# Two of eight parts of a depthwise convolution moved to TensorE as products with diagonal matrices, and every engine's order rewritten, in a decoder layer on 8 cores

## The chip, the cores and the metric

One Trainium2 chip, 8 cores (two dies of four). Each core gets 4 of the 32 batches and the same weights, and no core waits for another. The time is that of the slowest core in microseconds, as a median over runs of the program.

## What is computed

The reference is one layer with three parts, each closed by a residual and a layer norm. Batch 32, 128 tokens, width 256:

```
x = layernorm(x + attention(x))              # 16 query heads, 4 key heads of 64, rotary
x = layernorm(x + cross_attention(x, ctx))   # 16 heads of 16, additive mask
x = layernorm(x + ffn(x))

def ffn(x):                                  # hidden width 1024
    h = bit_linear(x, w1)                    # ternary weights, tokens rounded to 8 bits
    h = depthwise_conv1d(h, conv_w, conv_b)  # 3 taps along the tokens, one filter per channel
    return bit_linear(silu(h), w2)
```

`bit_linear` scales each token by its largest absolute value, rounds it, and takes the product with weights rounded to -1, 0 or 1.

## The kernel before, in words

A core holds everything in SBUF and works on its batches 0 to 3 one by one. Prefixes name the parts: `a_` self attention, `b_` cross attention, `c_` FFN. In each part an engine has a small function for one step of one batch (`b_scores(b)`), which waits for its semaphores, issues, and counts one up. Below these functions each engine has its own list of calls, written out by hand, in which the parts of different batches are interleaved. An engine works off its list strictly in order. So there are four orders (GpSimd, called POOL, from L540; ScalarE, ACT, from L781; VectorE, DVE, from L1160; TensorE, PE, from L1669), plus SyncE's list of loads and stores (SP, from L326). On TensorE a step can have further waits, given as pairs in its call, which tell when a bank of PSUM is free. The eight banks are given to the steps in the tables of L49 to L75.

The FFN of batch c (L28 to L36) has two parts i of 512 hidden channels, four chunks of 128 channels on the partitions each. Its steps are:

- TensorE turns the rounded tokens (`c_transpose_in`, L1623), ACT and DVE split them in a high and a low half (L730, L1089), and `c_project_up` (L1633) makes 16 fp16 products into one bank: channels on the partitions, tokens along the row.
- The convolution: `c_centre` (L734) takes the centre tap and the bias, four ACT instructions of 128x128 from PSUM to `y`. `c_left_tap` and `c_right_tap` (L1103, L1108) add the two others, four DVE instructions of 128x127 each (`c_taps`, L1095).
- `c_turn_h` (L1645) turns the result to tokens on the partitions, by four TensorE transposes. ACT applies SiLU to the bank (`c_silu`, L750), DVE takes the largest value per token (`c_hidden_max`, L1112, and the scale from L1116), POOL or DVE rounds (`c_round_hidden`, L386), TensorE turns back (`c_turn_q`, L1652), ACT copies to fp16 (`c_quantised`, L761), and `c_project_down` (L1659) makes 8 products of 256 columns.
- Then DVE adds the residual and takes the moments (L1135 to L1153), POOL makes the reciprocal deviation (L448), ACT normalises (`c_layernorm`, L755), SP stores.

The two parts of the lists that matter most for what follows are the start, where DVE sets the matrix of ones (L913) with which TensorE makes twelve products ahead of its first real one (`warm`, L1401), and where weights arrive in pieces of 256 columns that ACT and DVE split in two halves (L625, L925); and the stretch from `b_scores(3)` to `c_turn_h(3, 1)` on TensorE, in which the end of the cross attention and the FFN of all batches are mixed. There POOL's `b_rsd` and `b_norm_bias` (L487, L536) feed ACT's `b_layernorm` (L776), and `c_round_x` and `c_dequant_x` (L490, L509) feed `c_transpose_in`.

Of the kernel before, what the change touches and what calls it, by code (L numbers as in the profile page):

```python
# [6 lines left out]
B, S, D = 32 // CORES, 128, 256  # L7
# [3 lines left out]
P = 128  # L11
# [33 lines left out]
ROUND_VECTOR = tuple((c, i) for c in range(4) for i in range(2))[5:]  # L45
MASK_PE = 4


K_PROJ = (7, 6)  # L49
Q_PROJ = ((3, 5), (2, 7), (1, 2), (6, 1))  # L50
A_V = (7, 5)
TABLES_T = 2
MASK_T = 0
A_S = ((3, 0, 7, 4), (6, 5, 2, 1), (4, 6, 0, 7), (6, 3, 4, 5))
A_MAXT = (5, 4, 5, 1)
A_W = ((0, 3), (1, 2), (0, 2), (1, 5))
A_SUM = (3, 1, 7, 5)
A_SPR = ((3, 4), (1, 3), (6, 2), (1, 5))
A_WO = (3, 2, 2, 3)
A_X1T = (1, 7, 0, 1)  # L60
B_K = (5, 2)
B_V = (6, 7)
B_Q = (4, 7, 0, 7)
B_S = ((3, 0, 4, 6), (1, 5, 7, 2), (4, 0, 6, 3), (5, 4, 0, 2))
B_MAXT = (7, 4, 2, 6)
B_W = (4, 2, 1, 0)
B_RT = (6, 5, 1, 4)
B_OT = (5, 5, 1, 4)
B_WO = (1, 7, 3, 4)
C_X = (6, 6, 6, 0)  # L70
C_UP = ((7, 1), (6, 3), (6, 4), (5, 2))
C_TH = ((2, 5), (1, 5), (3, 3), (4, 1))
C_TQ = ((1, 4), (7, 6), (4, 3), (1, 7))
C_DOWN = (7, 5, 0, 1)
W_TOTAL = 2  # L75
# [13 lines left out]
def decoder_layer(nc, x, x_t, ctx_t, mask, w_qkv, w_o, bo, xwq, xwk, xwv, xwo, xbq, xbk, xbv, xbo,  # L89
# [5 lines left out]
    with ctx:  # L95
# [3 lines left out]
        def sem(name):  # L99
# [67 lines left out]
        x2 = x1  # L167
        nbb = sb("nbb", [B, 1])
# [50 lines left out]
                "res", "st", "mv", "ve", "rstd", "nb", "out"))  # L219
        stored = sem("stored")  # L220
# [15 lines left out]
        ROUND_DONE = places(ROUND_VECTOR, c_rounded, ROUND_POOL, c_prounded)  # L236
        SILU_DONE = places((), None, SILU_SCALAR, c_sact)
# [157 lines left out]
        def _(pool):  # L395
# [143 lines left out]

            constants()  # L540
            spread_picks()
            spread_tables()
            b_context_high(0)
            b_context_low(0)
            a_sum(1, 0)
            a_sum(1, 1)
            a_sum(3, 0)
            b_context_high(1)
            a_sum(3, 1)
            b_context_low(1)  # L550
            head_picks()
            a_sum(4, 0)
            a_sum(4, 1)
            a_xbias(0)
            a_xbias(1)
            a_xbias(2)
            a_xbias(3)
            a_sum(5, 0)
            a_sum(5, 1)
            a_out_low(0, 0)  # L560
            a_out_low(0, 1)
            a_rsd(0)
            a_layernorm(0)
            x1_bias(0)
            a_out_low(1, 0)
            a_out_low(1, 1)
            a_rsd(1)
            a_layernorm(1)
            ternary_clamp(0)
            x1_bias(1)  # L570
            a_out_low(2, 0)
            a_out_low(2, 1)
            a_out_low(3, 0)
            a_out_low(3, 1)
            a_rsd(2)
            a_layernorm(2)
            x1_bias(2)
            ternary_clamp(1)
            a_rsd(3)
# [1264 lines left out]
```

## Time and profile before

| | |
|---|---|
| median of 3 runs | 160.09 us (159.85 to 160.12) |
| the profiled execution, its own time | 158.82 us |
| its span, first to last instruction (core 1, the slowest) | 157.0 us |
| spans of the 8 cores | 140.6 to 157.0 us |
| busy on core 1: TensorE, VectorE, ScalarE, GpSimd | 87%, 72%, 55%, 41% of the span |
| HBM read and written, mean over the span | 8.14 and 0.52 MB, 55 GB/s |

A row of the trace names the line, the engine, the operation, what is written and read, and the shape. A timeline row gives start and duration of a run of like instructions. TensorE's records overlap, since each includes the drain of the array: what a product costs is read from start to start. An fp32 product has two records, a transpose or an fp16 product one. PE is TensorE, PEld its weight loads, DVE VectorE, ACT ScalarE, POOL GpSimd, SP SyncE.

### The profile page before, as it was taken

Reading aid. Unit: us, or ns where it says so; the run is one execution under the profiler, and the core shown is the slowest. Engines: PE = TensorE matmul, PEld = TensorE weight load, DVE = VectorE, ACT = ScalarE, POOL = GpSimd, SP = SyncE. Lnnn points to the kernel's source line nnn. Section 1 sums busy time; section 2 is a strip of 40 time slices with the busy share of each in tenths; the row PEclk is TensorE's granted clock in tenths of the full one; section 3 lists DMA queues with packets and bytes.
Section 4 is the critical chain, followed back from the end, with each engine's and each line's share of the span. In section 5 each row is a group of like instructions: output and inputs, shape, how many; then the busy total and the mean of one; then the engine's idle time right before and its main releaser. Section 6 shows DMA issues by size and latency. Waiting matters only on the chain. (4 is left out here: it accounts for less than half of the span.)

```text
span 157.0 us, 3517 instructions; the slowest of 8 cores (140.6 to 157.0 us)
## 1 busy us (share of the span) xinstructions
PE 136.2 (87%) x1310; PEld 96.1 (61%) x1310; DVE 113.2 (72%) x274; ACT 87.1 (55%) x163; POOL 63.6 (41%) x106
## 2 busy tenths in 40 slices
PE   0699999989999999999999997799789788795960
PEld 0698875545543852747656883577475576695740
DVE  0549999894668853661896777953979898979970
ACT  3455211053948426737473526776458978499452
POOL 7213707975005237119223863304333034900372
PEclk9999888888888888888888888888888888768887
DMA  4799858987000000000000000000000000000012
GB/s 139 155 288 234 155 67 248 294 234 253 19 0 0 4 0 6 0 0 4 0 2 4 0 0 6 0 0 4 0 0 4 2 0 0 6 0 0 0 37 97
DMA packets 11328, 8.88 MB, mean 57 GB/s; under 512 B 1328, under 2 KB 11056, under 8 KB 11312
## 3 DMA queue, kind: packets, MB, share of 16 engines
q1 hardware_dynamic: 10624, 8.28, 20.1%
q10 hardware_dynamic: 688, 0.39, 0.9%
q8 instruction: 10, 0.16, 0.5%
q14 instruction: 6, 0.05, 0.1%
HBM read 8.14 MB, written 0.52 MB: 55 GB/s over the span
## 5 line engine op out<-in xcount | busy, mean ns | idle before, releaser
L530 POOL TENSOR_TENSOR oT_l<-o,oT_h 128x512 f16<-128x512 f32 x8 | 10.2, 1279 | 20.6 <-ACT oT_h L623 20.6
L1099 DVE SCALAR_TENSOR_TENSOR stage<-bank,conv_sb,stage 128x127 f32<-128x127 f32 x64 | 17.3, 342 | 1.3 <-ACT stage L742 1.3
L742 ACT ACTIVATE stage<-bank,conv_sb 128x128 f32<-128x128 f32 x32 | 11.9, 463 | 4.6 <-issue 2.5
L978 DVE TRANSPOSE_TENSOR_REDUCE tmax<-bank 128x16 f32<-128x512 f32 x16 | 10.1, 686 | 5.9 <-PE bank L1450 5.3
L451 POOL TENSOR_TENSOR ve<-mv,eps_ln 128x1 f32<-128x1 f32 x12 | 2.7, 229 | 26.4 <-DVE mv L1017 15.1
L1031 DVE TENSOR_TENSOR bank<-bank,maskT 128x512 f32<-128x512 f32 x16 | 10.2, 689 | 2.6 <-PE bank L1570 2.6
L1370 PE MATMUL bank<-xt_h,w_l 128*128 128x256 f16 x40 | 11.8, 294 | 0.0
L1370 PE MATMUL bank<-xt_l,w_h 128*128 128x256 f16 x40 | 11.8, 294 | 0.0
L1370 PE MATMUL bank<-xt_h,w_h 128*128 128x256 f16 x40 | 11.7, 294 | 0.0
L681 ACT ACTIVATE probT<-bank 128x512 f32<-128x512 f32 x16 | 8.5, 600 | 5.2 <-PE bank L1467 5.2
L1370 PEld LDWEIGHTS bank<-w_l,w1q 128*128 128x128 f16 x128 | 9.6, 116 | 2.3 <-issue 2.1
L1002 DVE TENSOR_TENSOR o<-bank,o 128x512 f32<-128x512 f32 x8 | 5.5, 684 | 7.7 <-ACT o L623 4.8
L1370 PE MATMUL bank<-w_l,w1q 128*128 128x128 f16 x128 | 10.5, 254 | 0.6 <-DVE w_l L1092 0.3
L1040 DVE TRANSPOSE_TENSOR_REDUCE tmax<-bank 128x16 f32<-128x512 f32 x16 | 10.4, 689 | 0.0
L718 ACT ACTIVATE prob2T<-bank 128x512 f32<-128x512 f32 x16 | 8.4, 603 | 2.6 <-PE bank L1583 2.6
L1511 PE MATMUL bank<-wo_h,oT_h 128*128 128x256 f16 x32 | 9.8, 306 | 0.0
L1511 PE MATMUL bank<-wo_l,oT_h 128*128 128x256 f16 x32 | 9.8, 305 | 0.0
L1511 PE MATMUL bank<-wo_h,oT_l 128*128 128x256 f16 x32 | 9.8, 305 | 0.0
L1405 PE MATMUL bank<-ones 128*128 128x128 f32 x24 | 5.1, 404 | 5.3 <-DVE ones L913 5.3
L1478 PE MATMUL bank<-probT,v_sb 128*64 128x512 f32 x32 | 9.6, 714 | 0.0
L1450 PE MATMUL bank<-qT,kT 32*128 32x512 f32 x64 | 9.5, 716 | 0.0
L384 POOL TENSOR_TENSOR qT<-qT,prob2T 128x512 f32<-128x512 f32 x6 | 7.9, 1344 | 1.9 <-DVE prob2T L968 1.8
(171 smaller groups left out, 355.5 us busy)
## 6 DMA issues: line engine op xcount, KB each, us to landing
stage<-in_w_t SPq DMA_DIRECT2D x2, 1024.0 KB, 10.2
stage<-in_w_qkv SPq DMA_DIRECT2D x8, 128.0 KB, 5.9
prob2T<-in_w_o SPq DMA_DIRECT2D x1, 1024.0 KB, 17.7
stage<-in_w_qkv SPq DMA_DIRECT2D x2, 256.0 KB, 4.5
ct_in<-in_ctx_t SPq DMA_DIRECT2D x2, 256.0 KB, 6.0
x_in<-in_x SPq DMA_DIRECT2D x1, 512.0 KB, 15.0
out<-x_in SPq DMA_DIRECT2D x4, 128.0 KB, 1.8
xt_in<-in_x_t ACTq DMA_DIRECT2D x2, 128.0 KB, 3.8
```

What stands on the lines that cost most here:

```text
L530: pool.tensor_tensor(oT_l[:, b % 2, 4 * p:4 * (p + 1), :].rearrange("p c s -> p (c s)"), o[:, b % 2, 4 * p * S:4 * (p + 1) * S], oT_h[:, b ...
L681: act.activation(probT[:, b % 2, g, :, :].rearrange("p i s -> p (i s)"), bank[A_S[b][g]][:, :], ACT.Exp).then_inc(a_exp, 1)
L718: act.activation(prob2T[:, b % 2, j, :, :].rearrange("p i s -> p (i s)"), bank[B_S[b][j]][:, :], ACT.Exp).then_inc(b_exp, 1)
L742: last = act.activation(y[c][:, k].rearrange("p r s -> p (r s)"), bank[C_UP[c][i]][:, m * n:(m + 1) * n], ACT.Identity, scale=conv_sb[:, k ...
L978: dve.tensor_reduce(tmax[:, b % 2, g, 0:16], bank[A_S[b][g]][:, :].rearrange("p (n s) -> p n s", s=32), AX.X, ALU.max, apply_transpose=Tru ...
L1031: dve.tensor_tensor(at, at, maskT[:, b:b + 1, :].broadcast_to([P, 4, S]), ALU.add).then_inc(b_masked, 1)
L1040: dve.tensor_reduce(tmax2[:, b % 2, j, 0:16], bank[B_S[b][j]][:, :].rearrange("p (n s) -> p n s", s=32), AX.X, ALU.max, apply_transpose=Tr ...
L1099: last = dve.scalar_tensor_tensor(y[c][:, k, :, dst], src[:, m, :, frm], conv_sb[:, k, tap:tap + 1], y[c][:, k, :, dst], ALU.mult, ALU.add)
L1370: last = mm(out_, lhsT, rhs, start=(k == 0), stop=(k == n - 1))
L1450: last = mm(bank[A_S[b][g]][:, :], kT[at, half, t], qT[at, half, :, t], start=(half == 0), stop=(half == 1))
L1478: last = mm(bank[A_W[b][p]][64 * e:64 * e + 64, :], v_sb[:, b, g, :], probT[:, b % 2, g, :, :].rearrange("p i s -> p (i s)"), start=True, ...
L1511: last = mm(bank[A_WO[b]][:, 0:D], lhsT[:, b % 2, c, :], rhs[:, c, :], start=(c == 0 and t == 0), stop=(c == OC - 1 and t == 2))
```

## The change

The second part of batches 1 and 3 (`DIAG`) gets its convolution on TensorE. ACT copies the bank of `c_project_up` as it is to `padded`, four runs of 128 tokens with a zero on each side (`c_raw_copy`). POOL has made 16 diagonal matrices beforehand, three taps and the bias of four chunks (`diagonals`), and cleared `padded` (`padding`); both lie in the memory of `qT`, whose last use is the scores of the self attention. `c_turn_h` for these parts is one product of the ones matrix with the four bias diagonals (512 columns), and three products a chunk of the shifted rows with a tap's diagonal: tap, sum and turn to tokens in one. The centre, left and right taps of these two parts are gone. All four orders, the waits in TensorE's calls and the table of the banks are written anew; SP's list is the same.

```diff
+DIAG = ((1, 1), (3, 1))
+TAPPED = tuple((c, i) for c in range(4) for i in range(2) if (c, i) not in DIAG)
...
+        q_flat = qT[:, :, :, :].rearrange("p e i t -> p (e i t)")
+        diag = q_flat[:, 0:16 * P].rearrange("p (z m n) -> p z m n", z=4, m=4)
+        padded = q_flat[:, 2048:2048 + 2 * 520].rearrange("p (r n) -> p r n", r=2)
...
+            def diagonals(m):
+                pool.wait_ge(a_scored, G * B)
+                pool.wait_ge(l_conv, 16)
+                pool.wait_ge(k_id, 4)
+                for z in range(4):
+                    last = pool.tensor_scalar(diag[:, z, m, :], ident[:, :], conv_sb[:, 4 + m, z:z + 1], 0.0, ALU.mult, ALU.add)
+                last.then_inc(d_made, 1)
+
+            def padding():
+                pool.wait_ge(a_scored, G * B)
+                pool.memset(padded[:, :, :], 0.0).then_inc(d_pad, 1)
...
+            def c_raw_copy(c, i):
+                act.wait_ge(c_up, nth(c, i))
+                act.wait_ge(d_pad, 1)
+                if c >= BACK:
+                    act.wait_ge(c_hturned, nth(c - BACK, i))
+                evac(padded[:, slot(c), 0:516].rearrange("p (m s) -> p m s", m=4)[:, :, 1:1 + S],
+                     bank[C_UP[c][i]][:, :].rearrange("p (m s) -> p m s", m=4)).then_inc(c_raw, 1)
...
             def c_turn_h(c, i, *free):
-                pe.wait_ge(c_right, nth(c, i))
-                take(free)
-                for m in range(CHUNKS[c]):
-                    last = pe.transpose(bank[C_TH[c][i]][:, m * S:(m + 1) * S], y[c][:, CHUNKS[c] * i + m, 0, :], ident[:, :])
+                if (c, i) in DIAG:
+                    pe.wait_ge(d_made, 4)
+                    take(free)
+                    mm(bank[C_TH[c][i]][:, :], ones[:, :], diag[:, 3, :, :].rearrange("p m n -> p (m n)"), start=True, stop=False)
+                    pe.wait_ge(c_raw, RAW_PLACE[c, i])
+                    for m in range(CHUNKS[c]):
+                        at = m * (S + 1)
+                        for z in range(3):
+                            last = mm(bank[C_TH[c][i]][:, m * S:(m + 1) * S], padded[:, slot(c), at + z:at + z + S], diag[:, z, m, :],
+                                      start=False, stop=(m == CHUNKS[c] - 1 and z == 2))
+                else:
+                    pe.wait_ge(c_right, TAPS_PLACE[c, i])
...
```

POOL's new calls: `padding()` behind `x1_bias(1)`, `diagonals(0)` ahead of `x1_bias(2)`, `diagonals(1)` and `diagonals(2)` ahead of `a_rsd(3)`, `diagonals(3)` between `c_round_x(1)` and `c_dequant_x(1)`. The start of DVE's list:

```diff
-            a_tokens_low(0, 0)
             pick_partitions()
             weights_low(0)
+            a_tokens_low(0, 0)
             a_tokens_low(0, 1)
...
```

The start of TensorE's list becomes `warm(12)`, `a_project_k(0)`, `turn_tables()`, `a_project_q(0, 0)`, `a_project_q(0, 1)`, `a_project_q(1, 0, (a_prod, 2))`, `a_project_q(1, 1)`, `a_project_v(0)`, `a_project_v(1, (a_prod, 4))`, `a_project_k(1)`. Ahead of the scores of batch 3 it has, in order, `b_scores(2, (b_oT, 1), (b_nmax, 2))`, `b_shift(1)`, `b_project_out(0, (b_exp, 5))`, `b_weigh(1)`, `a_transpose_x1(3)`, `b_turn_max(2, (b_raw, 2))`, `b_project_q(3)`, `b_turn_raw(1)`, `b_shift(2)`. From there on:

```
b_scores(3, (b_exp, 9), (b_o, 2)), b_turn_out(1), c_transpose_in(0, (b_exp, 10)), b_weigh(2), b_project_out(1),
b_turn_raw(2), c_project_up(0, 0), b_turn_out(2), c_project_up(0, 1), b_turn_max(3, (b_oT, 3)), b_project_out(2),
b_shift(3), c_transpose_in(1, (b_exp, 13)), b_weigh(3), c_turn_h(0, 0), b_turn_raw(3), c_project_up(1, 0),
b_turn_out(3), c_transpose_in(2), b_project_out(3), c_project_up(1, 1), c_turn_h(0, 1), c_project_up(2, 0),
c_project_up(2, 1), c_turn_h(1, 0), c_turn_h(1, 1), c_transpose_in(3), c_turn_q(0, 0, (c_right, 4)), c_turn_q(0, 1),
c_project_up(3, 0), c_project_up(3, 1, (c_hq, 1)), c_turn_h(2, 0, (c_hq, 2)), c_project_down(0, (c_right, 5)),
c_turn_q(1, 0), c_turn_q(1, 1), c_turn_h(2, 1, (c_raw, 2)), c_turn_h(3, 0, (c_sact, 5)), c_turn_h(3, 1),
c_project_down(1), c_turn_q(2, 0), c_turn_q(2, 1, (c_sact, 8)), c_turn_q(3, 0), c_turn_q(3, 1),
c_project_down(2), c_project_down(3)
```

On ACT `c_raw_copy(1, 1)` and `c_raw_copy(3, 1)` stand in the place of the centre taps of those parts, `ternary_shift(1)` moves behind `b_raws(2)`, and `c_layernorm(0)` moves ahead of `c_quantised(3, 0)`. DVE's four `b_mask_scores(3, ...)` all stand ahead of its `b_col_max(3, ...)` as before; its taps of batch 3 are now `c_left_tap(3, 0)` and `c_right_tap(3, 0)` alone.

## Rows read from the trace of the kernel before

**Rows 1.** The cores: span and mean granted TensorE clock, as a share of 2.4 GHz

```profile
core 1: 157.0 us, clock 0.823
...
core 2: 142.6 us, clock 0.979
...
core 4: 156.4 us, clock 0.830
```

**Rows 2.** Engine totals, core 1, then core 2: busy us (share of the span) xinstructions

```profile
PE 136.2 (87%) x1310; PEld 96.1 (61%) x1310; DVE 113.2 (72%) x274; ACT 87.1 (55%) x163; POOL 63.6 (41%) x106
...
PE 118.5 (83%) x1310; PEld 85.3 (60%) x1310; DVE 111.8 (78%) x274; ACT 86.8 (61%) x163; POOL 64.0 (45%) x106
```

**Rows 3.** Stretches of core 1: us, busy us of PE, PEld, DVE, ACT, POOL, clock, DMA

```profile
20.00:90.00 70.00, 68.74 (x679) 41.78 (x678) 48.78 (x85) 35.48 (x56) 31.34 (x35) 0.81 0.23 64
90.00:108.00 18.00, 15.74 (x168) 11.46 (x165) 12.06 (x27) 11.16 (x20) 6.32 (x9) 0.81 0.01 1
108.00:145.00 37.00, 30.40 (x317) 24.55 (x317) 32.99 (x112) 26.82 (x62) 11.61 (x27) 0.78 0.01 2
```

**Rows 4.** Timeline of PE, core 1: start us, us, what [idle before <-releaser]

```profile
108.06 1.37 PE L1570 MATMUL bank<-q2T,k2T 32*128 32x128 f32 x32
...
143.02 1.77 PE L1649 MATMUL bank<-ident,stage 128*128 128x128 f32 x12 [1.64 <-DVE stage L1099]
...
149.33 2.31 PE L1665 MATMUL bank<-w2q,w_h 128*128 128x256 f16 x16
```

**Rows 5.** Timeline of PE, core 2

```profile
95.24 1.17 PE L1570 MATMUL bank<-q2T,k2T 32*128 32x128 f32 x32
...
135.20 2.21 PE L1665 MATMUL bank<-w2q,w_h 128*128 128x256 f16 x16
```

**Rows 6.** A stretch of core 2

```profile
120.00:130.00 10.00, 6.31 (x65) 4.99 (x62) 9.63 (x39) 8.03 (x21) 4.09 (x9) 1.00 0.01 2
```

**Rows 7.** Groups by line, core 1: xcount | busy us, mean ns | idle before

```profile
L1099 DVE SCALAR_TENSOR_TENSOR stage<-bank,conv_sb,stage 128x127 f32<-128x127 f32 x64 | 17.3, 342 | 1.3 <-ACT stage L742 1.3
L742 ACT ACTIVATE stage<-bank,conv_sb 128x128 f32<-128x128 f32 x32 | 11.9, 463 | 4.6 <-issue 2.5 <-PE bank L1370 2.0
```

**Rows 8.** Timeline of PE, core 1, cross attention and FFN

```profile
100.01 1.26 PE L1596 MATMUL bank<-prob2T,v 128*32 128x128 f32 x32 [0.17 <-ACT prob2T L718]
...
101.20 1.36 PE L1370 MATMUL bank<-x1T,xwq_w 128*128 128x128 f32 x8
...
102.38 0.70 PE L1605 MATMUL bank<-ident,o_raw 128*128 128x128 f32 x4
...
103.56 1.22 PE L1370 MATMUL bank<-xwo_w,ct_in 128*128 128x256 f32 x4
...
119.94 2.26 PE L1370 MATMUL bank<-w_l,w1q 128*128 128x128 f16 x32
...
146.94 2.57 PE L1656 MATMUL bank<-ident,stage 128*128 128x128 f32 x16
```

**Rows 9.** Timeline of POOL, core 1

```profile
1.49 1.80 POOL L407 MEMSET v<- 128x2048 f32 x1
...
96.50 0.19 POOL L451 TENSOR_TENSOR ve<-mv,eps_ln 128x1 f32<-128x1 f32 x1 [3.69 <-DVE mv L1017]
...
109.16 0.48 POOL L494 TENSOR_SCALAR xt_in<-x,s 128x256 f32<-128x256 f32 x1
```

**Rows 10.** Timeline of the start, core 1

```profile
5.28 5.06 PE L1405 MATMUL bank<-ones 128*128 128x128 f32 x24 [5.28 <-DVE ones L913]
...
10.48 2.55 DVE L928 SCALAR_TENSOR_TENSOR w_l<-stage,w_h 128x256 f16<-128x256 f32 x6 [1.30 <-ACT w_h L623]
...
11.93 0.27 PE L1370 MATMUL bank<-xt_h,w_h 128*128 128x256 f16 x1
```

**Rows 11.** A stretch of core 1, where its clock falls

```profile
136.00:138.00 2.00, 2.00 (x22) 2.00 (x21) 2.00 (x9) 0.56 (x2) 1.09 (x2) 0.51 0.06 12
```

**Rows 12.** The same place on core 4

```profile
135.00:140.00 5.00, 4.42 (x48) 3.92 (x48) 4.60 (x17) 3.10 (x10) 2.25 (x5) 0.81 0.02 5
```

More of the change, by code:

```diff
@@ L45 @@
 ROUND_VECTOR = tuple((c, i) for c in range(4) for i in range(2))[5:]
+DIAG = ((1, 1), (3, 1))
+TAPPED = tuple((c, i) for c in range(4) for i in range(2) if (c, i) not in DIAG)
 MASK_PE = 4
[L49 to L75, printed above, removed]
+K_PROJ = (0, 4)
+Q_PROJ = ((2, 5), (0, 3), (0, 1), (6, 2))
+A_V = (6, 2)
+TABLES_T = 6
+MASK_T = 2
+A_S = ((4, 3, 7, 5), (6, 1, 0, 2), (3, 6, 4, 1), (1, 6, 3, 0))
+A_MAXT = (1, 7, 7, 5)
+A_W = ((5, 7), (2, 7), (2, 4), (2, 3))
+A_SUM = (5, 0, 4, 5)
+A_SPR = ((5, 4), (5, 0), (4, 7), (3, 2))
+A_WO = (2, 7, 4, 6)
+A_X1T = (5, 5, 7, 1)
+B_K = (0, 4)
+B_V = (6, 3)
+B_Q = (2, 4, 7, 1)
+B_S = ((1, 6, 7, 0), (5, 2, 4, 1), (3, 6, 7, 0), (2, 1, 4, 3))
+B_MAXT = (3, 0, 2, 7)
+B_W = (3, 2, 7, 7)
+B_RT = (0, 4, 7, 7)
+B_OT = (3, 5, 7, 2)
+B_WO = (5, 5, 5, 3)
+C_X = (6, 2, 7, 4)
+C_UP = ((6, 0), (5, 4), (1, 0), (4, 1))
+C_TH = ((4, 2), (7, 5), (3, 1), (3, 7))
+C_TQ = ((1, 3), (6, 5), (5, 7), (3, 0))
+C_DOWN = (0, 1, 6, 5)
+W_TOTAL = 5
 def count(per_batch, b, j):
@@ L236, in decoder_layer @@
         ROUND_DONE = places(ROUND_VECTOR, c_rounded, ROUND_POOL, c_prounded)
+        RAW_PLACE = {p: n + 1 for n, p in enumerate(DIAG)}
+        TAPS_PLACE = {p: n + 1 for n, p in enumerate(TAPPED)}
         SILU_DONE = places((), None, SILU_SCALAR, c_sact)
@@ L590, in _ @@
             c_round_x(1)
+            diagonals(3)
             c_dequant_x(1)
@@ L901, in _ @@
             c_quantised(2, 1)
+            c_layernorm(0)
             c_quantised(3, 0)
             c_quantised(3, 1)
-            c_layernorm(0)
             c_layernorm(1)
@@ L1645, in c_turn_h @@
             def c_turn_h(c, i, *free):
-                pe.wait_ge(c_right, nth(c, i))
-                take(free)
-                for m in range(CHUNKS[c]):
-                    last = pe.transpose(bank[C_TH[c][i]][:, m * S:(m + 1) * S], y[c][:, CHUNKS[c] * i + m, 0, :], ident[:, :])
+                if (c, i) in DIAG:
[10 more added lines that the diff above has]
+                    pe.wait_ge(c_right, TAPS_PLACE[c, i])
+                    take(free)
+                    for m in range(CHUNKS[c]):
+                        last = pe.transpose(bank[C_TH[c][i]][:, m * S:(m + 1) * S], y[c][:, CHUNKS[c] * i + m, 0, :], ident[:, :])
                 last.then_inc(c_hturned, 1)
@@ L1736, in _ @@
-            b_weigh(0)
+            a_spread_inverse(2)
+            a_transpose_x1(0)
+            a_weigh(2, 0)
+            a_weigh(2, 1, (a_spr, 5))
+            a_turn_max(3, (a_x1T, 1))
+            a_project_out(1, 0)
+            a_shift(3)
+            b_project_q(0, (a_o, 5))
+            a_project_out(1, 1)
+            a_sums(3)
+            b_scores(0, (a_res, 2))
+            a_spread_inverse(3)
+            a_project_out(2, 0)
+            a_project_out(2, 1)
+            a_weigh(3, 0, (a_spr, 8))
```

395 lines of the change are left out of this document (192 added, 203 removed).

## The prediction

> **What bounds the kernel now.** I began with the view of the cores. Four cores set the time: on cores 0, 1, 4 and 5 the granted clock averages about 0.82 of 2.4 GHz and the span is about 157 us, on the other four it is about 0.98 and 142 us (one core of each kind, and core 4, stand in [rows 1]). The reader is to see that TensorE (PE) work is paid at 0.81 on the cores that count.
>
> The engine totals of cores 1 and 2 come next [rows 2]. PE is busy 136.2 us of 157.0 on core 1 and 118.5 us of 142.6 on core 2: PE loses 17.7 us to the clock and the span loses 14.4, so over the whole kernel a microsecond of PE work costs about 0.8. The stretches of core 1 show where [rows 3]. From 20 to 90 us PE is busy 68.7 us of 70. From 108 to 145 us, which is the FFN with the end of the cross attention, it is busy 30.4 of 37, while VectorE (DVE) is busy 33.0. In the FFN neither is free and neither is full.
>
> That stage has a test of its own. On core 1 the last score product starts at 108.06 and the last down projection ends at 151.64 (149.33+2.31): 43.6 us [rows 4]. On core 2 the same stretch is 95.24 to 137.41 (135.20+2.21): 42.2 us, with PE at full clock for most of it [rows 5], and DVE is busy 9.63 of 10 us in it [rows 6]. So in the FFN as it is ordered now a PE that is a fifth slower costs only 1.4 us, and DVE's taps are the nearest bound. This is the best argument for the change, and I come back to it as a rival.
>
> **What the change removes.** Two of eight half-batches of the convolution leave DVE and ScalarE (ACT). DVE loses 16 of 64 taps, 17.3/64 = 0.27 us each: 4.3 us [rows 7]. ACT loses 8 of 32 centre taps at 11.9/32 = 0.37 us (3.0 us) and gains two copies of 128x512 out of PSUM, each surely longer than one of 128x128: put at 0.6 each, ACT has 1.8 us less [rows 7]; it carries none of the sum, so the price matters little. PE loses eight transposes at 2.57/16 = 0.16 us, 1.3 us [rows 8].
>
> **What it adds on PE.** Each of the two parts is one fp32 product of 512 columns (the bias, through the ones matrix) and 12 of 128 columns. An fp32 product is two records. Eight records of 128 columns take 1.18 us from start to start (101.20 to 102.38, where the next group begins), 0.148 each. Four of 256 columns last 1.22, of which some 0.17 is the modelled end of the last, as with the eight (1.36 against 1.18): 1.05, 0.263 each, so two of 512 come to about 1.05 [rows 8]. A part is 1.05+24x0.148 = 4.6 us, both 9.2 us, net of the transposes **+7.9 us of PE work**. Both ends for it: if PE packed these products no better than the modelled length of the ones-products of the warm-up (24 in 5.06 us, 0.21 each, [rows 10]), a part is 6.1 us, 3 us more in all; if they ran as the transposes do (0.16 for a whole 128 columns), a part is 2.5, 4.2 less in all. I take 0.148, as that row is the same shape, type and stage.
>
> **POOL.** It gets 16 diagonal matrices and one clearing of 128x1040. No such row is there; a 128x256 tensor_scalar takes 0.48, so one diagonal is 0.24 (if time goes by columns) to 0.48; with 0.37, in between, all are 5.9 us. Clearing is about 0.9 (1.80 for 2048 elements). The first twelve and the clearing stand among the self attention's layer norms, before the fourth of which POOL waits 3.69 us for DVE's moments [rows 9]. I cost these at nothing; without that cover the x2 of batch 0, which three POOL steps behind them feed, would be up to 3 us late. The last four stand between round_x(1) and dequant_x(1), 1.5 us. What is late next is the transpose of batch 1's tokens, which by then waits for the 13th exponential anyway: 0.45 us beyond it, and PE's next step has to wait for the 16th. Nothing again.
>
> **The order, ahead of the FFN.** PE cannot gain much: all its idle time between 20 and 108 us is 1.26+2.26 = 3.5 us [rows 3], and the 2.26 of the last 18 us have successors in the new order: PE now waits for the maxima before scores(2), for an exponential before project_out(0) and before scores(3), and for a copy before turn_max(2), which I count at 0.5+0.7+0.7+0.4 = 2.3 us. At the start the ones-matrix is now set before DVE's first wait, so the twelve warming products can start at about 1.7 us and not at 5.28. But the first query product needs three pieces of weights, and DVE makes the third's low part from 10.48 to about 11.3, behind DMA and ACT; before, the product starts at 11.93 [rows 10]. The 0.6 us won is given back: project_q(1,0) now waits for the key's rope, which DVE can end at 14.4 at the earliest, where before it starts at 14.55. Then project_v(1) waits for the next rope, 0.4 us. SP's queue is not changed and ACT's first loads aren't. **+0.4 us.**
>
> **The order, in the FFN.** I laid PE's new list from scores(3) to turn_h(3,1) end to end: scores 1.25, seven pairs of transposes 2.1, turn_max 0.15, twelve groups of four 7.2, two weigh 2.4, three project_out 4.8, shift 1.2, eight project_up 8.8, one down 1.05, two diagonal parts 9.2: 38.2 us. Before, the stretch lasts from 108.06 to 144.79 (143.02+1.77), 36.7 us, waits and all [rows 4]. The units follow [rows 8]: 0.148 a record, so 0.55 to 0.6 for a group of four transposes; six records of 256 columns for project_out; half of 2.2 for one project_up; 1.19 for weigh (100.01 to 101.20), and as much for shift and scores. The waits that I can't fill are early: 0.5 us at turn_max(3), whose last column maxima stand behind four mask additions, 0.8 between shift(3) and the 13th exponential, 1.2 more before weigh(3), which needs the 16th, and 0.5 spread over the rest. From weigh(3) on PE always has its input: I walked DVE's and ACT's lists beside it, and DVE ends right_tap(3,0) 0.6 us before PE asks for it, where before PE waits 1.64 us for the last tap [rows 4]. So turn_h(3,1) ends 41.2 us after scores(3), **+4.5 us**: the bound has passed from DVE to PE, and the 4.3 us of taps buy only the 1.64 us and the shorter waits.
>
> Two terms take some back. Ahead of scores(3) PE has 1.9 us less to do (turn_out(1), 0.3, and project_out(1), 1.6, now stand behind it): **-1.9 us.** And behind turn_h(3,1), batch 2 is already rounded, so the last chain is SiLU 0.6, maximum 0.67, clip and scale 0.35, two roundings 0.9, turn 0.75, copy 0.7 and, because c_layernorm(0) now stands before quantised(3,0) on ACT, 0.6 more, then the product 1.1, with 0.5 of hand-overs: 6.2 us against 6.9 (144.79 to 151.64): **-0.7 us.** What follows the last down projection is unchanged.
>
> **Sum:** +0.4-1.9+4.5-0.7 = +2.3 us on a profiled execution whose span is 157.0 and whose own time is 158.8 us: 159.3 and 161.1. The median of the runs is 160.09, 1.3 above it, so I say 162.4.
>
> The granted clock enters once. On core 1 it falls to 0.51, the 1.2 GHz level, from 136 us on, after a thinly used stretch, while core 4 stays at 0.81 and ends 0.6 us sooner [rows 1, 11, 12]. My walk is all at 0.81, as PE is denser now; that 0.6 is therefore in it. The Trainium skill, TensorE: Matmul & The Clock Gate, Part 4, says that transposes don't count as PE activity for the gate; by that rule products in the place of transposes keep the clock up here, and the trace of core 1, where transposes and gaps precede the fall, agrees.
>
> **Rivals.** *DVE's relief wins.* For it: the 42.2 against 43.6 us [rows 4, 5]. Per microsecond of PE work that is 1.4/6 = 0.2, so +7.9 costs 1.8, while -4.3 on an engine that is 0.9 busy is worth 0.7 of it, 3.0; net -1.2 us, 158.9. It decides if the two diagonal parts fall where PE would have been idle. Against it: PE had only 6.6 us idle in those 37 us, and 7.9 don't go into 6.6. 0.27.
>
> *The clock falls at the start.* The warm-up now ends at about 6.8 us, and from some 9.1 to 11.3 PE has nothing. If the clock falls to 1.2 GHz, the first two query products take 5.2 us and not 2.6, and PE-bound as the next 80 us are, about 2 us stay: 164.4. Against it: PE rests 2.2 us at most. 0.15. The Trainium skill, same page, Part 1, has it that throttled is the default and activity releases it; by it the rest can bring the loss, and the warming products at 0.21 us each do look like the lower level [rows 10].
>
> *The new order closes the waits as well.* Of the 3.0 us of waits in the FFN and the 2.3 ahead of it, 2.2 go: 160.2. 0.08, split between no change and a little slower.
>
> **How the numbers follow.** Forecast 0.50 (161 to 164), the others 0.27, 0.15 and 0.08. Under 0.2% (0.3 us, what a measurement can tell): 0.03 of the relief case and 0.03 of the last. Faster 0.24, same 0.06, slower 0.70. The range leaves out the outer part of the relief case and of the bounds: 158.4 to 165.4. The forecast's own is 161.0 to 164.0.
>
> **What would show it.** Right: turn_h(3,1) with 26 records lasting 4.6 us, PE without a gap of 0.5 us from weigh(3) to it, DVE idle in front of its maxima, PE total about 144 us, 41 us from scores(3) to its end. Wrong: gaps of over 3 us in that stretch (then DVE or ACT still leads), records of the diagonal part at 0.1 or at 0.2 us, the first query product starting after 13 us, or POOL's diagonals followed by waits of ACT for nbb. Faster than before would mean that scores(3) starts before 104 us, or that the stretch lasts under 38.

## The result, and the profile after

The changed kernel takes **146.64 us** (146.22 to 147.16, 4 runs) against 160.01 (159.85 to 160.12, 4 runs): 0.917 of the time, interval 0.912 to 0.923. The forecast was 162.4. The view of the cores shows first that another quantity has moved than those which the forecast added up (changed kernel; span and mean granted clock):

```profile
core 0: 143.9 us, clock 0.987
...
core 4: 143.2 us, clock 0.984
```

No core is at 0.82 any more. Cores 0, 1, 4 and 5 have lost 12.8 to 14.8 us, while cores 2, 3, 6 and 7, at 0.97 to 0.99 before, went from 140.6–142.9 to 142.1–143.7. The changed kernel is no faster than the old one is where that has its clock [rows 1].

The engine totals of the changed kernel's core 0, against [rows 2]:

```profile
PE 124.5 (87%) x1354; PEld 91.2 (63%) x1354; DVE 109.4 (76%) x258; ACT 84.3 (59%) x157; POOL 69.0 (48%) x123
```

PE has 44 records and 6.0 us more than core 2 had before, DVE 16 instructions fewer. Core 1 before had 136.2 us of PE work for fewer instructions: that difference was the clock. The stretches of core 0, against [rows 3] and [rows 6] (columns as there):

```profile
20.00:90.00 70.00, 65.84 (x779) 42.62 (x776) 55.87 (x102) 40.38 (x66) 42.64 (x56) 1.00 0.24 65
...
110.00:115.00 5.00, 4.70 (x32) 4.17 (x32) 3.81 (x13) 3.83 (x9) 1.24 (x3) 0.71 0.00 0
120.00:130.00 10.00, 9.46 (x95) 8.46 (x94) 9.49 (x32) 7.20 (x18) 3.85 (x8) 1.00 0.00 1
```

From 20 to 90 us core 0 issues 779 records at 1.00 where core 1 issued 679 at 0.81. From 120 to 130 us PE is busy 9.46 of 10, where core 2 was busy 6.31. Around 112 us the clock falls a short while to the 1.2 GHz level. The timeline of PE, core 0, against [rows 4, 5, 10]:

```profile
1.59 5.49 PE L1434 MATMUL bank<-ones 128*128 128x128 f32 x24 [1.59 <-POOL ident L411]
...
11.47 0.28 PE L1399 MATMUL bank<-xt_h,w_h 128*128 128x256 f16 x1 [1.50 <-DVE w_l L961]
...
14.66 0.27 PE L1399 MATMUL bank<-xt_h,w_h 128*128 128x256 f16 x1 [0.40 <-DVE kT L1002]
...
96.01 1.17 PE L1599 MATMUL bank<-q2T,k2T 32*128 32x128 f32 x32 [0.92 <-ACT prob2T L743]
...
118.80 1.02 PE L1678 MATMUL bank<-qT,ones 128*128 128x512 f32 x2
119.66 2.84 PE L1683 MATMUL bank<-qT 128*128 128x128 f32 x24
122.33 0.38 PE L1659 MATMUL bank<-ident,xt_in 128*128 128x128 f32 x2
...
130.18 2.84 PE L1683 MATMUL bank<-qT 128*128 128x128 f32 x24
132.85 1.04 PE L1705 MATMUL bank<-w2q,w_h 128*128 128x256 f16 x8
...
136.32 2.21 PE L1705 MATMUL bank<-w2q,w_h 128*128 128x256 f16 x16
```

A diagonal part lasts 122.33-118.80 = 3.5 us. From scores(3) to the last down product it is 138.53-96.01 = 42.5 us. Over the cores: before, the four with their clock start scores(3) at 94.9 to 95.8 and take 40.5 to 42.7 us from there; the eight of the changed kernel start at 95.4 to 96.0 and take 41.4 to 42.7. The groups by line (POOL's of core 0 too), against [rows 7, 9]:

```profile
L1132 DVE SCALAR_TENSOR_TENSOR stage<-bank,conv_sb,stage 128x127 f32<-128x127 f32 x48 | 13.2, 341 | 0.2
...
L767 ACT ACTIVATE stage<-bank,conv_sb 128x128 f32<-128x128 f32 x24 | 9.0, 482 | 0.1
...
L553 POOL TENSOR_SCALAR qT<-ident,conv_sb 128x128 f32<-128x128 f32 x16 | 6.1, 400 | 0.1
```

So two questions: why no core falls to 0.81 any longer, and what the change is worth at equal clock. Where and when the old kernel falls, the stretches of cores 0 and 2 of before show:

```profile
core 0 of [0, 1, 2, 3, 4, 5, 6, 7], span 156.8 us
...
14.00:15.00 1.00, 1.00 (x12) 0.90 (x10) 1.00 (x4) 0.00 (x0) 0.65 (x2) 1.00 0.97 278
15.00:16.00 1.00, 1.00 (x11) 0.82 (x9) 1.00 (x3) 0.00 (x0) 1.00 (x1) 0.82 0.94 309
16.00:20.00 4.00, 4.00 (x33) 3.33 (x31) 4.00 (x8) 1.06 (x1) 2.63 (x3) 0.81 0.87 152
20.00:40.00 20.00, 19.48 (x132) 11.63 (x130) 15.64 (x27) 5.98 (x10) 11.87 (x15) 0.81 0.75 214
...
core 2 of [0, 1, 2, 3, 4, 5, 6, 7], span 142.6 us
...
20.00:40.00 20.00, 19.18 (x176) 12.33 (x176) 17.19 (x33) 9.16 (x12) 11.87 (x15) 1.00 0.66 204
```

Core 0 falls at 15 us and stays there to its end; core 2 doesn't fall. Cores 0 and 1 go together, and so do 4 and 5.

### The profile page after: what moved, and what is told of

The parts are those of the page before. It is cut to its first block, busy times and chain, and to the rows that moved or that the text cites. A ratio compares the mean times of both kernels' runs of the same rounds, so it can differ in the third digit from the quotient of the medians.

```text
span 143.9 us, 3606 instructions; the slowest of 8 cores (142.1 to 143.9 us)
## 1 busy us (share of the span) xinstructions
PE 124.5 (87%) x1354; PEld 91.2 (63%) x1354; DVE 109.4 (76%) x258; ACT 84.3 (59%) x157; POOL 69.0 (48%) x123
## 4 chain that ended last, share of the span: by engine, by line
PE 60%; DVE 19%; ACT 5%; DMA 5%; issue 5%; SPq 3%; POOL 1%; POOLq 0%; DVEq 0%; ACTq 0%
PE bank L1399 15%; PE bank L1540 7%; PE bank L1479 6%; PE bank L1507 5%; DMA stage<-in_w_qkv 5%; PE bank L1612 3%; PE bank L1530 3%; DVE stage L1132 3%; PE bank L1518 3%; PE bank L1496 3%; PE bank L1599 2%; SPq L328 2%; PE bank L1625 2%; ACT prob2T L743 2%; PE bank L1683 2%
## 5 line engine op out<-in xcount | busy, mean ns | idle before, releaser
L1132 DVE SCALAR_TENSOR_TENSOR stage<-bank,conv_sb,stage 128x127 f32<-128x127 f32 x48 | 13.2, 341 | 0.2
L1399 PE MATMUL bank<-w_l,w1q 128*128 128x128 f16 x128 | 8.9, 230 | 0.2
L767 ACT ACTIVATE stage<-bank,conv_sb 128x128 f32<-128x128 f32 x24 | 9.0, 482 | 0.1
L1399 PEld LDWEIGHTS bank<-w_l,w1q 128*128 128x128 f16 x128 | 8.3, 104 | 0.9 <-issue 0.7
L1540 PE MATMUL bank<-wo_h,oT_h 128*128 128x256 f16 x32 | 8.7, 273 | 0.0
L1540 PE MATMUL bank<-wo_l,oT_h 128*128 128x256 f16 x32 | 8.7, 272 | 0.0
L1540 PE MATMUL bank<-wo_h,oT_l 128*128 128x256 f16 x32 | 8.7, 272 | 0.0
L961 DVE SCALAR_TENSOR_TENSOR w_l<-stage,w_h 128x256 f16<-128x256 f32 (+1 forms) x11 | 4.6, 456 | 5.3 <-ACT w_h L648 5.2
L724 ACT ACTIVATE k2T<-bank,kbias,kscale 128x512 f32<-128x512 f32 x4 | 2.9, 774 | 9.6 <-PE bank L1399 9.6
L1479 PE MATMUL bank<-qT,kT 32*128 32x512 f32 x64 | 8.0, 612 | 0.6 <-DVE nmax L1017 0.5
```

What stands on the lines that cost most here:

```text
L767: last = act.activation(y[c][:, k].rearrange("p r s -> p (r s)"), bank[C_UP[c][i]][:, m * n:(m + 1) * n], ACT.Identity, scale=conv_sb[:, k ...
L1132: last = dve.scalar_tensor_tensor(y[c][:, k, :, dst], src[:, m, :, frm], conv_sb[:, k, tap:tap + 1], y[c][:, k, :, dst], ALU.mult, ALU.add)
L1399: last = mm(out_, lhsT, rhs, start=(k == 0), stop=(k == n - 1))
L1479: last = mm(bank[A_S[b][g]][:, :], kT[at, half, t], qT[at, half, :, t], start=(half == 0), stop=(half == 1))
L1540: last = mm(bank[A_WO[b]][:, 0:D], lhsT[:, b % 2, c, :], rhs[:, c, :], start=(c == 0 and t == 0), stop=(c == OC - 1 and t == 2))
```

## The experiments

A "fall" below is a core whose mean granted clock is under 0.9 in an execution. In the comparisons without a fall, and with each kernel's own spans, the price of the work can be read; the count of executions with a fall says what an order does to the clock. Three chips took part, and the old kernel ran beside each group.

### First group: the parts of the change one by one

The old kernel took 159.5 to 160.6 us here in 7 runs, with a fall in each.

**The early ones alone, on the old orders** (DVE's list of before):

```diff
-            a_tokens_low(0, 0)
             pick_partitions()
             weights_low(0)
+            a_tokens_low(0, 0)
```

> The kernel before, with one change in VectorE's list: the matrix of ones is set before its first wait, so TensorE warms up from 1.6 us and not from 5.3. Theory S (the start decides: the rests that an early warm-up leaves ahead of 15 us keep the granted clock from falling to 0.81): all cores at 0.97 or more, slowest span about 143, time 146 to 147. Rival D (the density of TensorE's work over the whole kernel decides, or what the new orders do later): four cores at 0.82 as before, 159 to 161. If only a part of the start matters, say the waits for the ropes behind it, it also stays at 160.

Measured: 144.16, 144.97 and 145.9 us without a fall, 159.8 and 160.35 with two and six cores at 0.81 to 0.82. Setting the ones ahead of DVE's first wait removes the fall in some executions and not in others: neither theory's account holds for all five.

**The diagonal products alone, on the old orders, banks and waits**:

```diff
             def c_turn_h(c, i, *free):
-                pe.wait_ge(c_right, nth(c, i))
...
+                if (c, i) in DIAG:
...
-            c_centre(1, 1)
+            c_raw_copy(1, 1)
...
-            c_left_tap(1, 1)
-            c_right_tap(1, 1)
```

(and the same for batch 3; POOL's calls where the change has them.)

> The kernel before in all its orders and banks, with the convolution of the two parts on TensorE put in its place. Theory S: the start is untouched, so four cores fall to 0.81 at 15 us as before; on those the two parts cost TensorE 7.9 us more against 4.3 us of taps, so 161 to 165, and on the cores at full clock the span stays within 1.5 us of 142.6. Rival D (the diagonal products themselves keep the clock up): all cores at 0.97 or more, under 148.

Measured: 166.58 to 167.13 us in 4 runs, all with falls, in the profiled one on all eight cores from 17 to 20 us on. The products don't keep the clock, and in the old order they cost about 6.5 us. The cores that kept their clock took 148.5 to 150.8 us, where the expectation allowed 1.5 us around 142.6.

**The changed kernel with the late ones** (the first diff reversed, on the new orders):

> The changed kernel with one thing undone: VectorE's first instruction is again the low half of the tokens, so the matrix of ones comes 4 us later. Theory S: the warm-up runs into the first products without a rest and some cores fall to 0.81, 159 to 164. Rival (the later waits of the new start, for the ropes, are what counts, or the whole order): still all cores at 0.97 or more, 146 to 148.

Measured: 147.73, 147.79, 147.94 us without a fall; 162.9 and 162.53 with cores 2 and 3 alone at 0.83, whose spans were 160.5 to 161.1 while the other six kept to 142.7–144.9. The new orders hold the clock in three of five runs without the early ones: theory S has two of the five, its rival three.

**The changed kernel with all eight parts tapped by DVE**:

```diff
-DIAG = ((1, 1), (3, 1))
+DIAG = ()
...
-C_TH = ((4, 2), (7, 5), (3, 1), (3, 7))
+C_TH = ((4, 2), (7, 5), (3, 2), (3, 7))
```

with `c_centre` and the two taps back beside those of the first parts, and POOL's calls gone.

> The changed kernel in its new orders, but with all eight parts tapped on VectorE; the two parts' taps stand behind the first part's of their batch, and one bank is another. Theory S: start as in the changed kernel, all cores at 0.97 or more; TensorE has 6.5 us less to do at full clock and VectorE 4.3 more, in an order that was not made for it: 146 to 150. Rival D (the diagonal products keep the clock up): four cores at 0.82, 158 or more.

Measured: 151.5 to 152.25 us in 4 runs, no fall. So the new orders keep the clock without any diagonal product. Yet this is 5.3 us over the changed kernel, and more than the 146 to 150 expected. PE's timeline of core 0 and two of its stretches show why:

```profile
95.30 1.17 PE L1598 MATMUL bank<-q2T,k2T 32*128 32x128 f32 x32 [0.92 <-ACT prob2T L738]
...
119.35 0.87 PE L1688 MATMUL bank<-ident,stage 128*128 128x128 f32 x4 [2.23 <-DVE stage L1127]
122.51 0.69 PE L1658 MATMUL bank<-ident,xt_in 128*128 128x128 f32 x2 [2.30 <-POOL xt_in L522]
...
137.40 3.27 PE L1695 MATMUL bank<-ident,stage 128*128 128x128 f32 x16 [2.00 <-POOL stage L400]
...
141.88 1.03 PE L1704 MATMUL bank<-w2q,w_h 128*128 128x256 f16 x8 [0.33 <-ACT w_h L784]
```

```profile
120.00:130.00 10.00, 7.70 (x67) 7.01 (x66) 8.46 (x33) 6.12 (x15) 4.17 (x8) 0.68 0.01 2
130.00:140.00 10.00, 5.96 (x31) 4.59 (x29) 9.44 (x30) 4.29 (x9) 2.49 (x7) 0.67 0.00 0
```

The FFN stretch is 142.91-95.30 = 47.6 us. PE is held up three times by 2.0 to 2.3 us: once by a tap itself, and twice by a rounding of POOL whose scale DVE makes behind taps (for the second, POOL waits 5.04 us for a scale that DVE has ready behind sixteen taps). From 120 to 140 us the clock averages 0.67 to 0.68, partly at the 1.2 GHz level. In the new orders, which were laid out for them, the diagonal products win about what they lose in the old. The taps stand here behind those of the first part of their batch; no order laid out for eight tapped parts beside the other changes was run.

### Second group: the start, on a day when the old kernel fell later

The same chip, but the old kernel now took 152.2 to 153.5 us in nine of 11 runs, 144.6 and 159.56 in the others. Four kernels were meant to say what in the start matters.

**The rests filled**: to the changed kernel 13 and 5 products of real data in TensorE's rests around the two query products.

```diff
             turn_tables()
+            fill(13)
             a_project_q(0, 0)
             a_project_q(0, 1)
+            fill(5)
```

> The changed kernel with TensorE's rests at the start filled: 13 products of 256 columns of real data, whose result nobody reads, ahead of the first query product, and 5 ahead of the third. They fall in time in which TensorE had nothing. Theory S (the rests in the first 15 us are what keeps the clock at full speed): the granted clock falls to 0.81 on pairs of cores in most runs, which then take 161 to 165. Rival L (it is the whole of the denser or thinner running behind 15 us, or other things of the order): still no run with a core at 0.82, 146 to 148.

Measured: 145.57 to 146.33 us in 4 runs, no fall, where theory S wanted one in most. Beside it the old kernel fell in ten of 11.

**One wait of the change, on the old kernel**:

```diff
-a_project_q(1, 0, (t_copied, 1))
+a_project_q(1, 0, (t_copied, 1), (a_prod, 2))
```

> The kernel before with one wait added on TensorE: the third query product also waits for the key's rope, as in the new order; that is a rest of about half a microsecond at 14.6 us, and no earlier start. Theory S in its narrow form (a rest just ahead of 15 us is enough): most runs with all cores at full clock, 143 to 147. If the rests must be longer or several: pairs of cores at 0.82 in all runs, 159.5 to 161.

Measured: 144.22, 152.65, 153.04, 153.42, 154.93 and 160.24 us. Stretches of its core 0:

```profile
40.00:50.00 10.00, 9.89 (x123) 5.51 (x119) 8.77 (x13) 6.95 (x12) 3.52 (x2) 1.00 0.01 2
50.00:60.00 10.00, 9.73 (x94) 5.75 (x95) 5.76 (x14) 6.77 (x10) 5.00 (x6) 0.94 0.01 2
60.00:70.00 10.00, 10.00 (x173) 6.70 (x175) 4.97 (x10) 4.87 (x11) 4.62 (x5) 0.81 0.01 2
```

It falls at 56 us, long after the start, and again stays. So the start is not the only place. Neither the 143 to 147 us of the narrow theory nor the 159.5 to 161 of its rival came in most runs.

**Both, on the old kernel** (early ones and the wait):

> The kernel before with both: the matrix of ones first, and that wait. The run with the early ones alone had cores at 0.82 in two of five executions. Theory S: the more rests, the rarer, so at most one of six here and the others at 144 to 146.5. Rival L: two or three of six again at 159 to 161.

Measured: 152.4 to 153.07 us, falls in all 8 runs, at 56 us on the profiled core 0. Theory S wanted one in six at most; in that execution the clock is kept past 15 us and lost at 56.

**The early ones and the diagonal products, on the old orders**:

> The early ones and the diagonal products, in the orders of before. It measures the products at full clock: beside the early ones alone (144.2 to 145.9), TensorE has 24 records of 0.12 and two of 0.44 for each part less the transposes, 3.2 us a part, against 2.15 of taps. Where VectorE leads: 143 to 145; where each part's products stand on the path with their full length: 149 to 152, as the 6.5 us of the same change at 0.81 are some 5 at full clock. I expect the second. Fewer than half the executions with a core at 0.82.

Measured: 159.03 to 166.22 us, falls in all 5 runs, where fewer than half were expected; so the products' price at full clock couldn't be read here. The start of the change and its products together don't make the changed kernel; its order of the rest is needed.

### Third group: a chip on which the old kernel never fell

Here the old kernel took 144.26 to 145.37 us in 17 runs, without a fall.

**The changed kernel as it is**:

> The changed kernel as it is, to count on the same chip at the same time as the others: no core at 0.82 or 0.87 in any of eight executions, 145.5 to 147.5; the kernel before beside it mostly at 152 to 160. If the changed kernel is only likelier and not sure to keep its clock, one or two of them stand at 153 or more.

Measured: 145.79 to 146.7 us in 6 runs, no fall, ratio 1.011 (1.009 to 1.013). **At equal clock the change makes the kernel 1.1% slower, 1.6 us.** That is the prediction's sign.

**The old kernel with the low halves of its fp16 pairs zero** (as in this line, and likewise for the tokens, context and outputs):

```diff
-last = dve.scalar_tensor_tensor(low, full, WS, high, ALU.mult, ALU.subtract)
+last = dve.scalar_tensor_tensor(low, full, 0.0, high, ALU.mult, ALU.mult)
```

> The kernel before with the same instructions in the same orders, but the low halves of the split fp16 products (of tokens, context, attention output and weights) are made as zeros, so that part of the computation, the correction below fp16, is left out. Theory C (what brings the clock to 0.81 is the power that real data draw in dense products on several cores): the fall comes in clearly fewer executions than in the kernel before beside it, and those without it take 144 to 145. Rival T (the times at which TensorE works decide, whatever the data): the executions spread as those of the kernel before.

Measured: 144.34 to 145.72 us in 10 runs, ratio 1.003 (1.001 to 1.006). With no fall to remove, zeros don't make it faster, and neither theory is tested.

**The changed kernel with its output projections packed**: each `a_project_out(z, 1)` directly behind `a_project_out(z, 0)`.

> The changed kernel with only the four output products of batches 0 and 1 of the self attention put together again in pairs, as they stood before (24 fp16 products in a row, twice, at about 49 and 62 us). If runs of dense products of that length are what brings the fall at 56 us in the kernel before, pairs of cores go to 0.81 from 50 to 65 us on in some executions, 153 to 156. If the place of the products behind the scores matters, or the start, it stays at 145.5 to 148 in all.

Measured: 148.25 to 149.6 us and once 164.69, where cores 2 and 3 had 0.82 and cores 0 and 1 0.90. This is the one fall that this chip showed, too few to blame the packing.

**The old kernel with the early ones and a rest ahead of two output projections** (`a_turn_max(3)` moved ahead of them):

> The kernel before with the early ones and, on TensorE, the transpose of the maxima of batch 3 ahead of the output products of batch 1. It waits for VectorE there, a rest of about 2 us at 55 us, just where the clock fell in the kernel before and in its two variants. If that dense stretch (scores of batch 3, then 24 products) brings the fall, it comes in none or one of seven executions, which take 146 to 148 without it. If the fall is only put off: pairs of cores at 0.81 from 60 to 75 us, 153 to 157.

Measured: 147.81 to 149.22 us, ratio 1.028 (1.025 to 1.031), no fall; as the old kernel had none either, it says only what the rest and the early ones cost together.

### Fourth group: the counts repeated on the chip that falls

The old kernel: 159.48 to 160.5 us, 11 runs, a fall in each.

> The changed kernel as it is. If the kernel before beside it falls to 0.81 or 0.87 on pairs of cores (152 to 160): this one in none or one of its executions, 146 to 147, so a ratio of 0.91 to 0.96. If the kernel before keeps its clock (144.6): 146.2, a ratio of 1.011. A third way, both falling alike, would mean that the first measurement was chance.

The changed kernel: 145.54 to 148.04 us in 6 runs, no fall, ratio 0.913 (0.907 to 0.918).

> The kernel before in its own orders with the diagonal products in place. On its cores at full clock the span was 148.5 to 150.8 in the first run, against 141 to 142.5 of the kernel before. So if no core falls: 151 to 153, a ratio of 1.045 to 1.06, three quarters of which is TensorE's 6.4 us on the path. If cores fall: 159 to 167. A result under 148 would say that the products cost less than the TensorE time that they take.

The diagonal products on the old orders: 165.26 to 167.97 us in 6 runs, all with falls. In the profiled one cores 4 and 5 kept their clock, so their price can be read at both levels (the cores, then PE's timeline of core 4):

```profile
core 0: 163.7 us, clock 0.815
...
core 4: 149.5 us, clock 0.987
```

```profile
89.87 0.44 PE L1548 MATMUL bank<-ident,x 128*128 128x128 f32 x2 [1.71 <-POOL x L470]
90.24 1.27 PE L1625 MATMUL bank<-prob2T,v 128*32 128x128 f32 x32
91.43 2.08 PE L1399 MATMUL bank<-x1T,xwq_w 128*128 128x128 f32 x8
...
98.57 0.61 PE L1599 MATMUL bank<-q2T,k2T 32*128 32x128 f32 x12
...
142.10 2.21 PE L1705 MATMUL bank<-w2q,w_h 128*128 128x256 f16 x16
```

144.31-98.57 = 45.7 us for the FFN stretch at full clock, 3.5 more than core 2 before. And scores(3) comes 3.3 us later, most of it in the first and third row: PE waits 1.71 us for the x1 of batch 3, which POOL makes behind eight diagonals, and behind that rest the query product takes 2.08 us in place of 1.1, as the granted clock is 0.50 from 91 to 94 us. POOL, in turn (its timeline, same core):

```profile
84.57 3.12 POOL L553 TENSOR_SCALAR qT<-ident,conv_sb 128x128 f32<-128x128 f32 x8
87.65 0.19 POOL L459 TENSOR_TENSOR ve<-mv,eps_ln 128x1 f32<-128x1 f32 x1
```

Its layer norm of batch 3 starts at 87.65 without a wait, where core 2 before starts it at 85.40 after waiting 2.24 us. So at full clock the cover for these diagonals was 2.2 us and not the 3.69 of [rows 9]. On core 0 at 0.81 PE doesn't wait there; a part takes 4.3 us and the FFN stretch 51.2, against 43.6.

> The kernel before with the matrix of ones set first. If the kernel before falls: this one in fewer of its executions (two of five in the first run, all of those of the kernel before). If no core falls: 144.2 to 145.2, within 0.4% of the kernel before, as the first query product waits for its weights either way.

The early ones alone: 145.06, 146.16, 146.96, and 159.91, 160.39 with falls.

> The changed kernel with the ones set late. If the kernel before falls: this one in some executions, more often than the changed kernel itself, with spans of 160 to 161 on the pairs that fall, which is what the changed order takes at 0.81. If no core falls: 147.5 to 148.2, 1.5 us over the changed kernel, since its start lacks the head start that its order counts on.

The changed kernel with the late ones: 147.31 to 147.53 us in 5 runs, no fall, ratio 0.920 (0.918 to 0.922). So the early ones are worth about 1 us (147.4 against 146.4) besides. Falls in some executions were expected here, and none came.

### Fifth group: a third chip, with short falls

The old kernel took 146.53 to 148.51 us here in 15 runs, its cores at mean clocks of 0.94 to 0.98: none is a fall by the measure above, but a short one hides in such a mean, as the next run shows.

> The changed kernel with TensorE's rests of the start filled with products of real data. If the kernel before beside it falls at 15 us in nearly all executions: theory S wants cores at 0.82 here too in half or more of them (160 to 162); if none of five or more falls, the rests at the start are not what keeps the clock. If no core of the kernel before falls, 145.5 to 146.5 and nothing is told.

The filled rests again: 147.51 to 150.61 us in 12 runs and once 162.69. In the profiled one the clock was 0.82 to 0.87 from 15 to 20 us on all eight cores, 0.81 from 20 to 30, and back at 1.00 between 32 and 40 us. Core 2:

```profile
15.00:20.00 5.00, 5.00 (x41) 4.17 (x39) 5.00 (x10) 1.66 (x2) 2.18 (x2) 0.82 0.95 184
20.00:40.00 20.00, 18.65 (x132) 11.90 (x131) 17.92 (x31) 5.58 (x8) 13.89 (x18) 0.84 0.67 206
40.00:60.00 20.00, 19.97 (x265) 11.47 (x267) 14.28 (x23) 16.81 (x25) 7.11 (x7) 1.00 0.01 2
```

It is no faster than the old kernel beside it (ratio 1.003, 1.000 to 1.007). The changed kernel without the filling did not run there, so this doesn't say whether the filling brought the falls, nor whether the changed order keeps its clock on this chip.

> The kernel before with the low halves of the split fp16 products as zeros (the correction below fp16 is left out). If the kernel before falls: theory C (power drawn by the data) wants clearly fewer falls at unchanged orders, and 144.3 to 145.7 in the executions without; theory T (times alone) wants every execution at 159.5 to 161. If no core of the kernel before falls, 144.3 to 145.7 again.

The zero low halves again: 143.58 to 145.39 us in 5 runs, ratio 0.977 (0.973 to 0.982), against 1.003 on the chip without falls. On this chip zeros in part of the data win 2.3% from the same instructions, as the clock is kept (0.98 to 1.00 on all cores in the profiled run). This shows it for the short falls of this chip; on the chip with the lasting ones zeros were not run.

### The counts

| kernel, first and fourth group | executions with a fall |
|---|---|
| before | 18 of 18 |
| before, early ones | 4 of 10 |
| before, diagonal products | 10 of 10 |
| changed, late ones | 2 of 10 |
| changed, taps in place of the products | 0 of 4 |
| changed | 0 of 6 (and 0 of 10 in the first measurement and on the second chip) |

On the day of the late falls (second group): before 10 of 11, with one wait 5 of 6, with early ones and the wait 8 of 8, with early ones and diagonal products 5 of 5, changed with filled rests 0 of 4. Counts this small set apart none from all; they don't set 2 of 10 apart from 0 of 6 or from 4 of 10. And the new orders are no safeguard everywhere: on the two other chips variants of the changed kernel fell once in 5 (packed) and once in 13 (filled rests), the old kernel in none of 32.

## Why the prediction was wrong, point by point

**The step that failed** is the first paragraph's, that TensorE's work "is paid at 0.81 on the cores that count". The forecast took the fall as a given of the chip and put every term of its sum on top of it. The runs show that it is a property of this kernel's order on this chip: the old kernel falls in every execution there, the changed one in none, and what separates them is the order (the diagonal products alone: 10 of 10 fall; the new orders without them: none of 4). That is worth 160.0-144.6 = 15.4 us, by the old kernel on the chip where it doesn't fall (and in its one execution without a fall on this chip); the change costs 1.6 at full clock, and 160.0-15.4+1.6 = 146.2, against 146.64 measured. No rival had this; a view that was read, four cores at 0.82 beside four at 0.98 in one execution of one program, held the question. A case "the fall goes away" had a price in [rows 1], about 14 us.

**Which part of the order does it** is settled only in part. The early ones take the old kernel from 18 of 18 to 4 of 10, the rest of the new orders takes it to 2 of 10, both together to 0 of 6. On the day of the late falls the early ones (with the wait) don't help, 8 of 8, and the new orders (with filled rests) do, 0 of 4. One added wait doesn't do it, and a fall can come at 15 us or at 56. The stretches show no simple difference. From 20 to 40 us the changed kernel's PE is busy 18.06 us on all eight cores, the old one's, where it has its clock, 19.2, 19.5, 18.3 and 19.6 (cores 2, 3, 6 and 7); but from 40 to 90 us the changed one is the denser, 47.8 us against 46.5. With the late ones it is at 17.6 to 18.1 us from 20 to 40 us and fell twice in ten. Nor is a rest just ahead of 15 us needed: the changed kernel has one on most cores from 14 to 15 us, but with the late ones PE is busy through that microsecond on all eight cores of both profiled executions, and the clock stays at 1.00. Filling the rests at the very start brought no fall in four runs of the second group, when the old kernel's falls came late; what it would do when they come at 15 us stays open.

**What kind of fall it is.** By the trace it is to 0.81, mostly on pairs of cores, under steady work of PE. The short falls of the third chip depend on the data (0.977 against 1.003 with zeros); for the lasting ones that was not shown. The Trainium skill, TensorE: Matmul & The Clock Gate, Part 1, tells of a peak-current limiter that takes a die to 13/16, or 0.8125, of the clock once three cores run dense products, and of zeroed inputs that run unthrottled. The level agrees here, and on the third chip the dependence on data; in place of the whole die the traces show two of its four cores at 0.81 beside two at full clock.

**At 0.81** the sum of +2.3 us can't be tested on the changed kernel, which never ran there. The nearest are the two runs with late ones and fallen cores, 162.5 and 162.9; less the 1 us of the late ones they are 1.3 to 1.7 over the 160.2 of the old kernel beside them. By that the size was nearly right, an argument and not a measurement.

**At full clock**, term by term, by the medians over the eight cores on the chip without falls (the old orders from the run with zeros, which is as long as the old kernel there). Ahead of the FFN: forecast +0.4-1.9 = -1.5, measured 95.0 to 95.8, **+0.8**; the two units moved behind scores(3) bought nothing, as it now waits 0.92 us for an exponential, and project_out(0) as much. FFN with the closing chain: forecast +4.5-0.7 = +3.8, measured 41.2 to 42.5, **+1.3**. PE at full clock has room that it lacks at 0.81 (6.31 us busy of 10, [rows 6]). The medians give +2.1 for a core, the slowest core decides and gives +1.6. That +2.1 is near the forecast +2.3 is luck: one term was put 2.3 us too low, the other 2.5 too high, and both for the other clock. A diagonal part: 3.5 us, and 4.3 at 0.81, where the forecast said 4.6; its upper bound (6.1) and its lower one (2.5) both fall away. DVE's taps: 17.3-13.2 = 4.1 us less, forecast 4.3. ACT's centre taps: 11.9-9.0 = 2.9, forecast 3.0. POOL's diagonals: 6.1 us, forecast 5.9. Costing them at nothing holds only with the new order of PE: there weigh(1) and a projection stand ahead of the transpose of x1, and no wait for POOL is left at it; in the old order they cost PE 1.7 us at full clock (fourth group). The transpose of batch 1 waited 1.5 us behind the last four, but weigh(3) behind it still had to wait for its exponential. The start: first query product at 11.47 and the rope's wait to 14.66, forecast 11.3 and 14.4.

**The signs.** What was said of PE in the FFN came: from weigh(3) to the end of turn_h(3,1) it has no gap over 0.39 us, and each diagonal part has its 26 records. What stood for "wrong" or "faster" came as well, nearly all of it by the clock: records of 0.11 us and not 0.148 (0.13 at 0.81, fourth group), PE busy 124.5 us and not 144, scores(3) at 96.0, and 37 us from there to the end of turn_h(3,1). The 1.2 GHz level, which the prediction held off by products in the place of transposes, came on core 0 from 110 to 112 us (clock 0.50), behind a stretch from 106 to 108 in which PE was busy 0.48 us of 2, and not from 120 to 138, where the diagonal products stand (1.00). With taps it averages 0.67 to 0.68 from 120 to 140; but PE has its longest rests there too, so transposes and rests are not told apart.

**The rivals.** *DVE's relief wins* priced the exchange at -1.2 us. In the old order it is +6.5 us (the diagonal products alone), in the new -5.3 (changed against tapped, whose taps had no order of their own): its worth hangs on where PE's new work is put, the point that the rival named; the whole change still costs 1.6 at full clock. *The clock falls at the start* happened on one core of the changed kernel in the fourth group (clock 0.69 from 10 to 15 us on core 2), and its span, 142.8 us, is no longer for it. *The waits close* did not: 0.92 us at scores(3), 1.5 at the transpose of batch 1 and 0.6 ahead of the last turn are there.

**The range and the chances** took in prices of work, and of a clock that falls further at the start, but none of a clock that stays up; nothing in them could reach 146.6.

## What to carry to other kernels

Where some cores of one execution show a lower clock than others for the same program, ask whether the order can lose or keep that clock, and give it a case and a price of its own before adding up microseconds of work. Compare an old and a new order on cores with equal clock, and count executions with a fall on one chip at one time: the same kernel fell always, mostly late, or never, as chip and day had it. A gain of this kind belongs to the chip as much as to the kernel: this change is 8 to 9% faster where the old order falls and 1.1% slower where it doesn't.

## What the runs showed of the hardware

The granted clock goes down to 0.81, in most executions by pairs of cores (0 and 1, 2 and 3, 4 and 5, 6 and 7), at 15 to 20 us or at 56 us, and then stays there on one chip. On another it went down on all eight cores of the one profiled execution that shows it and came back between 32 and 40 us, and on a third the old kernel never lost it in 17 runs. An fp32 product of 128 columns on a 128x128 tile has two records of 0.11 us each at full clock (24 in 122.33-119.66 = 2.67 us). Behind a short rest of PE the 1.2 GHz level can come (clock 0.50 from 91 to 94 us, and a group of 2.08 us in place of 1.1, after 1.71 us of rest, fourth group). A diagonal of 128x128 takes POOL 0.39 us (eight in 3.12).
